# Preparing first rows before the weights, loading head rows before f1, and packing the last row tile of two aggregations

## The diff under test

Four parts. In layer 0, SyncE issues the loads of the first four row tiles ahead of the first weight load; VectorE and ScalarE make the first rows, and TensorE turns the first tile, ahead of the weights, whose turned slices go from PSUM straight into their high and low parts, with one semaphore step per slice. In layer 1, VectorE and ScalarE make the first row tile between the last steps of the codes, and part of tiles 1 and 2. In the aggregations of layers 1 and 2, the low part of the 20 rows of `Y`'s last tile is copied to partitions 64 to 83 of its high part, with the same codes beside it, so that the last neighbour block takes one matmul; and the last output tile is computed with 32 columns per matmul in four column groups, copied to SBUF, and summed by a float32 matmul with a 0/1 matrix `fold`. In layer 3, head rows 4 to 6 are loaded ahead of the f1 store and row 7 ahead of the f1 broadcast, and the staging buffers of the head outputs are four for the first four tiles. The copy in the codes is cleared by GpSimd ahead of the attention.

The diff, cut to its core:

```diff
@@ -26,6 +26,8 @@
 LONE = 32
+LANE = 32
+COPY = 64
 HEAD_BANKS = [2, 3, 6, 7]
@@ -215,6 +217,7 @@
         tri = carve(SMALL, 1348, [P], bf16)
+        fold = carve(SMALL, 1604, [LANE], f32)
@@ -225,6 +228,7 @@
         tmpx = carve(small2, 8640, [D], f32)
+        quarters = tmpx
         nf2 = carve(small2, 0, [H, NT], f32)
@@ -233,7 +237,8 @@
         grown = carve(small2, 2944, [NT, O], f32)
-        wst = [carve(Z, 52736, [H, OC], f32), carve(small2, 8664, [H, OC], f32)]
+        wst = [carve(Z, 52736, [H, OC], f32), carve(small2, 8664, [H, OC], f32),
+               carve(Yr, 22528 + 6 * NP, [H, OC], f32), carve(Yr, 22528 + 7 * NP, [H, OC], f32)]
@@ -262,6 +267,10 @@
             return (2 * h + part) * NT + j
+        def wh_slot(t):
+            return t if t < 4 else t % 2
@@ -373,14 +382,39 @@
                 return statistics, variance, add_eps, invert, normalise_rows, low_part
+            if part == "first rows":
+                add_sums(0, 0)
+                add_relu(0, 0)
+                return
+            if part == "first statistics":
+                statistics(0, 0)
+                variance(0, 0)
+                add_eps(0, 0)
+                return
+            if part == "first normalised":
+                invert(0, 0)
+                normalise_rows(0, 0)
+                return
+            if part == "first low":
+                low_part(0, 0)
+                for t in (1, 2):
+                    add_sums(t, t)
+                    add_relu(t, t)
+                    if t == 2:
+                        invert(1, 1)
+                        normalise_rows(1, 1)
+                    statistics(t, t)
+                    variance(t, t)
+                    add_eps(t, t)
+                return
             if l > 0:
...
             if part == "first tiles":
-                pipeline(dve, stages, until=0)
+                pipeline(dve, stages, period=4 if l < 2 else 2, until=0)
             else:
-                pipeline(dve, stages, period=4 if l < 2 else 2, begin=0 if part == "rest" else None)
-        def project_act(act, l):
+                pipeline(dve, stages, period=4 if l < 2 else 2, begin=-1 if l == 1 else 0 if part == "rest" else None)
+        def project_act(act, l, part="all"):
             b0 = NT * l
@@ -420,7 +454,21 @@
                 return
-            pipeline(act, [(-1, results)] + ([(1, transposed)] if l == 0 else []) + [(4, deviation), (3, high_part)])
+            stages = [(-1, results)] + ([(1, transposed)] if l == 0 else []) + [(4, deviation), (3, high_part)]
+            if part == "first deviation":
+                deviation(0, 0)
+                return
+            if part == "first high":
+                high_part(0, 0)
+                return
+            if l == 1:
+                deviation(1, 1)
+                deviation(2, 0)
+                high_part(1, 1)
+                pipeline(act, stages, begin=-1)
+                return
+            pipeline(act, stages, begin=0 if part == "rest" else None, until=0 if part == "first tiles" else None)
@@ -451,9 +499,7 @@
             b0 = NT * l
-            if l == 0:
-                pe.wait_ge(S("w_lo"), 1)
-            else:
+            if l > 0:
                 pe.wait_ge(S("wt"), 16 * sum(len(MATS[k]) for k in range(1, l + 1)))
@@ -468,13 +514,15 @@
                     for k in range(KT):
+                        if l == 0 and isinstance(t, int) and t == 0 and hpart == 0:
+                            pe.wait_ge(S("w_lo0" if k < KT - 1 else "w_lo"), k + 1 if k < KT - 1 else 1)
                         for dst, w in outs:
...
                 ins.then_inc(S("p_mm"), 1)
-            pipeline(pe, ([(1, turn_pe(pe))] if l == 0 else []) + [(0, products)])
+            pipeline(pe, ([(1, turn_pe(pe))] if l == 0 else []) + [(0, products)], begin=0)
@@ -493,6 +541,9 @@
                     project_dve(dve, l + 1, "first tiles")
+                if isinstance(t, int) and t == NT - 1:
+                    dve.wait_ge(S("g_part"), l)
+                    dve.tensor_copy(quarters[:, :], PS[:, 6 + s, :]).then_inc(S("g_quarters"), 1)
                 dve.wait_ge(S("g_mm"), b0 + t + 1)
@@ -521,7 +572,7 @@
                 if l == 1:
-                    dve.wait_ge(S("iso_in"), 16)
+                    dve.wait_ge(S("iso_in"), 32)
                 pipeline(dve, stages, until=0)
@@ -531,15 +582,31 @@
             pe.wait_ge(S("p_free"), NT * (l + 1))
+            pe.wait_ge(S("fold"), 5)
...
                     pe.wait_ge(S("g_t1"), b0 + t - 1)
+                if isinstance(t, int) and t == NT - 1:
+                    for j in range(NT):
+                        for part in range(2 if j < NT - 1 else 1):
+                            g = 2 * (j % 2) + part
+                            ins = pe.matmul(PS[LANE * g:LANE * (g + 1), 6 + s, :], blk[:, s, j, 0:LANE], Y[:, j, part, :],
+                                            start=j < 2, stop=j >= NT - 2 or j == NT - 3 and part == 1,
+                                            tile_position=(0, LANE * g))
+                    ins.then_inc(S("g_part"), 1)
+                    pe.wait_ge(S("g_quarters"), l)
+                    pe.matmul(PS[0:LANE, 6 + s, :], fold[:, :], quarters[:, :], start=True, stop=True)\
+                      .then_inc(S("g_mm"), 1)
+                    return
                 for j in range(NT):
-                    for part in range(2):
+                    if isinstance(t, int) and t == 0 and j == NT - 1:
+                        pe.wait_ge(S("y_copy"), 16 * l)
+                    for part in range(2 if j < NT - 1 else 1):
                         ins = pe.matmul(PS[:, 6 + s, :], blk[:, s, j, :], Y[:, j, part, :],
-                                        start=j == 0 and part == 0, stop=j == NT - 1 and part == 1)
+                                        start=j == 0 and part == 0, stop=j == NT - 1)
                 ins.then_inc(S("g_mm"), 1)
@@ -594,8 +661,6 @@
-            sp.dma_start(raw[0], w_self0.rearrange(by_rows, p=P)).then_inc(S("raw0"), 16)
             def load_x(t, s4):
@@ -603,7 +668,10 @@
                     sp.dma_start(x_stage[:, s4, :], x_in[bass.ts(t, P), :]).then_inc(S(f"x{s4}"), 16)
-            pipeline(sp, [(0, load_x)], period=4)
+            for t in range(4):
+                load_x(t, t)
+            sp.dma_start(raw[0], w_self0.rearrange(by_rows, p=P)).then_inc(S("raw0"), 16)
+            pipeline(sp, [(0, load_x)], period=4, begin=4)
@@ -708,7 +776,15 @@
               .then_inc(S("iso_in"), 16)
+            sp.wait_ge(S("b_code"), 3 * NT)
+            sp.dma_start(V[COPY:COPY + TAIL, NT - 1, :], V[0:TAIL, NT - 1, :]).then_inc(S("iso_in"), 16)
             pipeline(sp, [(6, load_x1), (-1, store_own), (2, turn_h1)], period=4, begin=2, until=NT + 1)
+            def copy_low(l):
+                sp.wait_ge(S("p_free"), NT * (l + 1))
+                sp.dma_start(Y[COPY:COPY + TAIL, NT - 1, 0, :], Y[0:TAIL, NT - 1, 1, :]).then_inc(S("y_copy"), 16)
+            copy_low(1)
             for s in range(2):
@@ -724,6 +800,7 @@
                 turn_sp(sp, 2, t)
+            copy_low(2)
             sp.wait_ge(S("p_mm"), 3 * NT)
@@ -748,6 +825,8 @@
+            for t in range(4, 7):
+                load_h(t)
             sp.wait_ge(S("r_sb"), 2)
@@ -763,13 +842,14 @@
                 sp.dma_start(out[(NT - 1) * P:N, cols], xs[0:TAIL, NT - 1, :]).then_inc(S("out"), 16)
+            load_h(7)
             load_frow(0)
-            sp.wait_ge(S("wh_ones"), 2)
+            sp.wait_ge(S("wh_ones"), 4)
             for t in range(NT):
-                if t + 4 < NT:
-                    load_h(t + 4)
+                if t >= 2 and t + 6 < NT:
+                    load_h(t + 6)
                 sp.wait_ge(S("wh_sb"), t + 1)
-                sp.dma_start(wh_rows[t], wst[t % 2].rearrange("p h o -> p (h o)")).then_inc(S(f"wh_out{t % 2}"), 16)
+                sp.dma_start(wh_rows[t], wst[wh_slot(t)].rearrange("p h o -> p (h o)")).then_inc(S(f"wh_out{t % 2}"), 16)
             sp.wait_ge(S("p_mm"), 4 * NT)
@@ -808,32 +888,40 @@
+            pool.memset(fold[:, :], 0.0).then_inc(S("fold"), 1)
+            for g in range(P // LANE):
+                pool.wait_ge(S("fold"), g + 1)
+                pool.affine_select(out=fold[:, :], in_=fold[:, :], compare_op=ALU.not_equal, fill=1.0,
+                                   base=-LANE * g, pattern=[[-1, LANE]], channel_multiplier=1).then_inc(S("fold"), 1)
+            pool.wait_ge(S("g_v"), NT)
+            pool.memset(V[COPY:COPY + LANE, NT - 1, :].bitcast(f32), 0.0).then_inc(S("v_clear"), 1)
+            pool.wait_ge(S("v_clear"), 1)
@@ -862,8 +950,11 @@
-            weight_act(*SPLITS[0])
-            project_act(act, 0)
+            project_act(act, 0, "first tiles")
+            for k in range(KT):
+                act.wait_ge(S("w_tr"), k + 1)
+                act.activation(parts_of(0)[:, 0, k, :], PS[:, 4 + k, :], ACT.Copy, scale=W_SCALE).then_inc(S("w_ev"), 1)
```

(54 more changed lines are left out.)

## The program it belongs to

```python
x = x + relu(h @ w_self.T + s[:, None] * sum(w_neigh, 1))          # layer 0, s = adj @ h[:, 0]
x = x + relu(concat(h @ W_self + b_self, agg @ W_nb + b_nb) @ W_comb + b_comb)   # layer 1, agg = mean over neighbours
x = x + leaky(h @ W_line.T + b_line) + where(cnt > 0, leaky(mean64 @ W_nb.T + b_nb), 0)   # layer 2, first 64 neighbours
x = x + elu(attention(h, 8 heads of 64, mask adj))                  # layer 3
# h = relu(layernorm(x)) at the head of each layer
```

## The kernel as it stood

| what | value |
|---|---|
| median of 3 runs | 1510.3 us |
| the profiled execution's own time | 1507.2 us |
| its span | 1505.1 us |
| mean granted TensorE clock | 0.972 |
| TensorE matmuls busy | 1389.1 us, 92% |
| VectorE busy | 1119.6 us, 74% |
| ScalarE busy | 735.9 us, 49% |
| aggregation matmuls (line 541) | 1936, 422.8 us |
| projection matmuls (line 473) | 1320, 292.6 us |
| attention matmuls (line 1375) | 7744, 446.6 us |

### Profiler output for the unedited kernel

How to read it: one execution, slowest core, us unless ns; L and a number is a source line. 1 busy time by engine, 2 the same in 40 slices (tenths; PEclk the granted TensorE clock), 3 DMA queues, 4 the chain that set the end, 5 groups by cost and what they waited for, 6 DMA issues and landing times.

```text
span 1505.1 us, 31975 instructions
## 1 busy us (share of the span) xinstructions
PE 1389.1 (92%) x13478; PEld 925.8 (62%) x13478; DVE 1119.6 (74%) x1926; ACT 735.9 (49%) x666; POOL 13.5 (1%) x24
## 2 busy tenths in 40 slices
PE   3998767699999999999999999989999999999996
PEld 2544656544444444444344444437999999999996
DVE  4728767899633333589667777669999999999996
ACT  3744768722200000122101111187999999999970
POOL 0010000000000000000000000001000000000000
PEclk9999789999999999999999999989999999999998
DMA  2287999555430001122222223364140340340310
GB/s 91 88 253 232 301 312 276 140 139 153 106 112 28 28 28 28 36 51 54 56 62 76 79 84 112 97 220 145 57 98 21 79 98 17 82 97 3 59 40 20
DMA packets 207181, 152.68 MB, mean 101 GB/s; under 512 B 174684, under 2 KB 174882, under 8 KB 201932
## 3 DMA queue, kind: packets, MB, share of 16 engines
q1 hardware_dynamic: 206784, 148.99, 35.9%
q10 hardware_dynamic: 288, 2.10, 0.3%
HBM read 91.77 MB, written 34.05 MB: 84 GB/s over the span
## 4 chain that ended last, share of the span: by engine, by line
PE 82%; DVE 7%; DMA 6%; issue 2%; ACT 2%; POOL 0%; SPq 0%; DVEq 0%; ACTq 0%; POOLq 0%
PE PS L541 28%; PE PS L1375 27%; PE PS L473 19%; DMA arena<-arena 5%; PE PS L570 3%; DVE rows L1130 2%; PE PS L1324 1%; PE PS L1293 1%; ACT neigh_code L902 1%; DVE arena L1212 1%; PE PS L434 1%; PE PS L1339 1%; PE PS L1343 1%; ACT small L889 0%; DMA arena<-h_rows 0%
## 5 line engine op out<-in xcount | busy, mean ns | idle before, releaser
L1375 PE MATMUL PS<-arena,rows 128*128 128x130 f16 x7744 | 446.6, 221 | 14.1 <-DVE rows L1130 14.1
L1375 PEld LDWEIGHTS PS<-arena,rows 128*128 128x128 fp8e5 x7744 | 445.3, 98 | 15.5 <-DVE rows L1130 15.3
L933 ACT ACTIVATE rows<-arena,small 128x2708 int8<-128x2708 f32 x176 | 432.2, 2537 | 13.1 <-DMA arena<-f_rows 6.8
L541 PE MATMUL PS<-rows,arena 128*128 128x512 f16 x1936 | 422.8, 380 | 5.4 <-DVE rows L361 3.4
L541 PEld LDWEIGHTS PS<-rows,arena 128*128 128x128 bf16 x1936 | 188.3, 98 | 231.5 <-DVE rows L361 3.9
L473 PE MATMUL PS<-arena 128*128 128x512 f16 x1320 | 292.6, 383 | 9.9 <-DMA arena<-arena 9.9
L473 PEld LDWEIGHTS PS<-arena 128*128 128x128 f16 x1320 | 129.3, 99 | 163.6 <-issue 15.3
L388 ACT ACTIVATE small<-small 128x1 f32<-128x1 f32 x88 | 17.5, 199 | 366.1 <-DVE small L310 366.1
L486 DVE TENSOR_SCALAR arena<-neigh_code 128x2816 bf16 (+1 forms) x44 | 71.2, 1618 | 129.6 <-PE PS L541 129.6
L1130 DVE SCALAR_TENSOR_TENSOR rows<-rows,small,neigh_code 128x677 int32<-128x677 int32 x176 | 154.5, 920 | 4.0 <-PE PS L1375 3.0
L1133 DVE SCALAR_TENSOR_TENSOR rows<-rows,neigh_code 128x677 int32<-128x677 int32 x176 | 139.8, 861 | 1.2 <-PE PS L1375 1.1
(11 more groups left out here) (164 smaller groups left out, 1105.0 us busy)
## 6 DMA issues: line engine op xcount, KB each, us to landing
rows<-in_adj SPq DMA_DIRECT2D x21, 1354.0 KB, 7.5
arena<-f_rows SPq DMA_DIRECT2D x8, 1408.0 KB, 10.4
self_rows<-arena SPq DMA_DIRECT2D x22, 256.0 KB, 3.1
arena<-self_rows SPq DMA_DIRECT2D x22, 256.0 KB, 2.6
x_rows<-rows SPq DMA_DIRECT2D x22, 256.0 KB, 2.0
h_rows<-arena SPq DMA_DIRECT2D x22, 256.0 KB, 2.0
arena<-h_rows SPq DMA_DIRECT2D x22, 256.0 KB, 2.7
arena<-x_rows SPq DMA_DIRECT2D x8, 704.0 KB, 7.9
```

The lines of the kernel that those rows point to most:

```text
L541: ins = pe.matmul(PS[:, 6 + s, :], blk[:, s, j, :], Y[:, j, part, :], start=j == 0 and part == 0, stop=j == NT - 1 and part == 1)
L933: act.activation(signs[:, s % SRING, 0:N], frow[h % 2][:, 0:N], ACT.Sign, bias=nf2[:, h, j:j + 1], scale=-1.0).then_inc(S("l_sign"), 1)
L1375: ins = pe.matmul(PS[:, b, c:c + 2 * OC], near8[:, unit(h, part, j) % RING, i * P:(i + 1) * P], piece[:, j].rearrange("p s c -> p (s c)"), ...
```

## Expected

TensorE's matrix work bounds the kernel where the change acts, except at four seams and in the transfer-paced mask stage. Gains 10 + 5 + 8.7 + 6.1 + 6.5 = 36.3 us give 1474 us, 8 in 10 between 1464 and 1486.

## On the chip

New time over old: 0.9754, so faster.

The changed kernel takes 1472.73 us (median of 4 runs, 1470.53 to 1473.38), the kernel before 1508.68 us (4 runs, 1505.73 to 1514.86). The ratio is 0.9754, 95% interval 0.972 to 0.9788. The profiled execution took 1470.53 us, its span is 1468.4 us.

What follows compares the result with a forecast made beforehand.

Steps and rivals of the forecast that it cites:

- Opening: Layer 0's start: with rows ready and weights converted slice by slice, tile 0 ends near 23.6 us; gain about 10 us.
- The mask stage: Between 158 and 298 us, paced by transfers: expected only to shift, with no gain or loss of its own.
- Entry of layer 1: TensorE's 9.9 us wait: first rows come earlier, codes and transposing transfer stay, VectorE must feed tile 1; gain 5 us.
- Aggregation of layer 1: 65 matmuls or 14.0 us less, against 3.4 us for the last tile and 1.9 us copy and fold; net 8.7 us.
- Aggregation of layer 2: Same packing, but the copy queues behind VectorE's normalisation, so the last tile lasts near 7.9 us; net 6.1 us.
- Heads: The 7.6 us wait for head rows mostly goes; estimated gain 6.5 us.
- 6.3 us of slack: Heads: ScalarE's signs start no earlier relative to this, but had 6.3 us of slack against VectorE.
- The strongest way to a slower kernel: Mask stage swallows opening's gain, column groups run in turn, late carry and f1 row delay codes and signs: 1519 us; slower 0.01.

## Review

### Why the prediction held in its sum, and where its steps missed

The kernel got 36 us faster because TensorE's first products begin at 16.2 instead of 29.7 us, its later waits are shorter, and it has 65 full-width matmuls less in each of two aggregations: by the stretches of the traces, 14.8 us come from the opening of layer 0, 9.6 and 6.0 us from the packed aggregations of layers 1 and 2, 4.0 us from the heads and 3.9 us from the entry of layer 1, and the mask stage was 1.6 us longer. The largest part was shown by itself: with the opening alone in the kernel before, the time was 1495.2 us against 1511.14 (ratio 0.9899, 0.9879 to 0.9918), and with the packing alone 1498.89 (0.991, 0.9886 to 0.9934). The prediction said 1474 us by a sum of 36.3 us; 1472.73 us were measured. Its sum is better than its terms, and that is luck: the opening and the aggregation of layer 1 gave 5.7 us more than said, the heads, the entry of layer 1 and the mask stage 5.2 us less.

- **Opening, 10 us said, 14.8 measured.** The mechanism was right: TensorE no longer waits 9.7 us for the first rows behind the weights. What was missed is in the size. The identity matrix, which TensorE needs to turn anything, was there 2.2 us earlier (TensorE starts at 11.1 instead of 13.4 us), which goes with the order of the loads in all seven traces. The first products took 2.75 us and not the 4.41 us that were carried over from the trace before: there they came shortly behind that wait, now they follow work. The turns of rows and weights took 5.0 us, 0.8 us less than summed. So tile 0's products ended at 18.9 us and not at 23.6.
- **The mask stage, paced by transfers, was to shift and not to grow: borne out.** With the opening alone, the gain arrived at the end in full (15.3 us by the times). The stage's own length scatters between 192 and 201 us from trace to trace, and the 1.6 us lie within that.
- **Entry of layer 1, 5 us said, 3.9 measured.** TensorE's first wait fell from 9.9 to 4.3 us, but it then waited 1.7 us for the second tile and 0.4 us later, since VectorE made that tile's rows only behind the first one's. The prediction named this limit and set it somewhat too low. No run had this part alone; the stretch took 128.4 to 129.4 us in the three traces without it and 124.0 to 124.7 us in the four with it.
- **Aggregation of layer 1, 8.7 us said, 9.6 measured.** The 65 matmuls less are there, and copy and fold took 1.8 us (a 0.79 us wait and 1.05 us), near the 1.9 us said. The last tile's 43 matmuls took 2.55 us, a factor of 3.6 against 43 of 0.216 us, where an overlap of 2.7 had been assumed. Ordered by group instead, so that neighbours share a group, they took 6.9 us and the aggregation 4.35 us more: the overlap is 2.7, as assumed, and carries most of it; the term missed that a narrow matmul takes 0.16 us and not 0.216 us by itself. The Trainium skill (TensorE: Matmul & The Clock Gate, section "Why this matters for your kernels") states that matmuls of few output rows run at the same time when each lands in a column group of its own, with 2.38 times for three of them; the trace agrees in kind, with 2.7 times for four groups.
- **Aggregation of layer 2, 6.1 us said, 6.0 measured.** The prediction let VectorE's normalisation of the tile before hold back the copy of the last tile's sums, and it did: the fold waited 3.7 us. With the 43 matmuls ordered by group, 4.36 us slower on TensorE, this stretch lost only 0.4 us.
- **Heads, 6.5 us said, 4.0 measured.** The 7.6 us wait for head rows is gone, as said; what it is worth was missed in two steps.
  - The prediction let ScalarE's signs (of f1 + f2) start no earlier and gave them 6.3 us of slack. Those 6.3 us are a later wait, of the signs for VectorE to free their ring of buffers. The place that counts is VectorE's product for the second half of the first head, which needs a value that ScalarE makes behind 22 signs of 53.9 us in all: it followed that value by 4.7 us before and by 0.8 us now. Counted from the first head matmul, the value came at 76.9 us before, behind a 2.7 us wait for GpSimd, and at 76.8 us now, since the signs began 2.5 us later (22.1 us against 19.6). They need the f1 broadcast, which now stands behind head rows in SyncE's order: it was issued 4.0 us behind the f1 store instead of 1.9, and 1.9 us again with the head loads put back. So at most 4.8 us could be gained at this product.
  - VectorE's waits for the stores of its own outputs, 12.6 us, have no term in the sum, and they kept the product 0.8 us behind that value. With the stores issued ahead of the next load they fell to 7.1 us, and VectorE then waited 2.4 us for ScalarE. From the first head matmul to the end only 0.5 us were gained, but the first row tile's twelve head matmuls happened to take 4.76 us there, at a granted clock of 0.57, and 3.15 us with the change; counted from their end it was 2.2 us (one run).

  With the head loads alone put back as they were, the trace took 5.05 us more from the first head matmul on, 3.9 of them behind the first row tile's head matmuls (4.26 us there, 3.15 with the change); the medians are 2.3 us apart with overlapping runs, so the size is settled only to some 2 to 5 us.

The strongest way to a slower kernel needed the mask stage to swallow the opening and the groups to run one after another; neither happened, though the f1 row did come late and the signs behind it, by 2.5 us. The time given for that case, 1519 us, stands there without a sum.

### What to carry to other kernels

Count the slack of an engine off the path at the instruction that the path will next need from it, not at the largest wait that the profile shows for it. A wait removed ahead of a stage with two nearly equal limits pays only up to the second one; here the removal of a 7.6 us wait was worth about 4 us between two traces. When a gap in front of TensorE closes, do not carry over the duration that the matmuls had behind the gap.

### What the runs showed of the hardware

Twelve matmuls of 128 x 512 that take 2.75 us in a stream took 4.41 us in the opening of the kernel before, where a 9.7 us gap and two row turns came ahead of them, and 4.28 us as the head matmuls of the first row tile, with the packing alone, where the fold had waited 3.73 us for VectorE just before. In the four traces with that 3.73 us wait these twelve took 3.15 to 4.76 us, in the three without it 2.75 us. Windows of TensorE (busy us per engine, then granted clock, DMA share, GB/s) from 926 to 931 us, in the changed kernel, where the fold waited 3.73 us, and with the last tile's 43 matmuls ordered by column group, where it waited 0.78 us:

```profile
926.00:931.00 5.00, 3.20 (x17) 0.91 (x18) 2.51 (x4) 0.67 (x3) 0.00 (x0) 0.66 0.07 23
```

```profile
926.00:931.00 5.00, 4.22 (x23) 1.45 (x20) 1.93 (x3) 0.63 (x1) 0.00 (x0) 1.00 0.14 54
```

The granted clock is 0.66 in the mean of the first stretch, so part of it ran at 1.2 GHz, and 1.00, or 2.4 GHz, in the second; the fold took 1.92 us in the first and 1.05 us in the second. So in these runs the shorter last tile, by the wait that it leaves, cost time of its own: with the packing alone, heads and attention took 1.1 us more than before. In the opening of the kernel before, the window in which the slow matmuls begin reads 1.00, so there they are shown but not their cause:

```profile
26.80:30.00 3.20, 2.15 (x17) 1.76 (x18) 3.17 (x14) 1.75 (x5) 0.00 (x0) 1.00 0.56 150
```

A matmul of 32 columns whose neighbours use the same column group took 0.16 us (6.9 us for 43), less than the 0.216 us of one of 128 columns with the same 512 columns streamed; why, no run here shows. And GpSimd's first work on the identity began 2.6 us earlier (9.89 instead of 12.53 us) when four row tiles instead of one weight matrix headed the load queue; the reason is open.
